# Where SyncE's queue holds the weight loads among the loads of keys, and how ScalarE spreads its page DMAs

### Which function is being tuned?

```python
q, k, v = x @ Wq.T, x @ Wk.T, x @ Wv.T          # 32 query heads, 8 key heads, D = 128
q, k = rope(rmsnorm(q) * q_norm_w), rope(rmsnorm(k) * k_norm_w)
kc, vc = k_cache[block_table], v_cache[block_table]   # 16 pages of 32 keys for each sequence
scores = q @ concat(kc, k).T / sqrt(D), masked by cache_seqlens
x = x + softmax(scores) @ concat(vc, v) @ Wo.T
```

### Which lines change?

The DMAs of weights move within `load_round`: from ahead of the keys of sequence 0 to behind them (`early`), and for part 2 to behind the new values at the end of the round (`late`). ScalarE issues the same 16 pages in steps 0 to 2 of a round, where it took steps 0 to 4.

```diff
-KEYS_AT = {0: range(0, 6), 1: range(6, 10), 2: range(10, 12), 3: range(12, 14), 4: range(14, 16)}
+KEYS_AT = {0: range(0, 6), 1: range(6, 11), 2: range(11, 16)}
...
-            def load_round(m, i, kg, ki, store=True, load=True, landing=()):
+            def load_round(m, i, kg, ki, store=True, load=True, early=(), late=()):
...
                 if store:
                     store_stream(m - 3, i + (TILES - 3))
-                for load_part, g, part in landing:
-                    load_part(g, part)
                 if kg is not None:
                     load_keys(m - 1, kg, ki, 0)
                 if load:
                     load_stream(m - 2, i + (TILES - 2))
                 load_deltas(m - 1)
+                for load_part, g, part in early:
+                    load_part(g, part)
                 for b in range(1, 2) if kg is not None else ():
                     load_keys(m - 1, kg, ki, b)
...
                 load_values(m - 1)
+                for load_part, g, part in late:
+                    load_part(g, part)
...
-            load_round(2, 2, 0, 1, store=False, load=False, landing=((load_output_weights, 0, 1),))
+            load_round(2, 2, 0, 1, store=False, load=False, early=((load_output_weights, 0, 1),))
...
             with sp.Fori(1, GROUPS) as g:
                 load_weights(g, 0)
-                load_round(g * TILES, 0, g - 1, TILES - 1, landing=((load_weights, g, 1), (load_weights, g, 2)))
-                load_round(g * TILES + 1, 1, g, 0, landing=((load_output_weights, g, 0),))
-                load_round(g * TILES + 2, 2, g, 1, landing=((load_output_weights, g, 1),))
+                load_round(g * TILES, 0, g - 1, TILES - 1, early=((load_weights, g, 1),), late=((load_weights, g, 2),))
+                load_round(g * TILES + 1, 1, g, 0, early=((load_output_weights, g, 0),))
+                load_round(g * TILES + 2, 2, g, 1, early=((load_output_weights, g, 1),))
```

### Where does the old version spend its time?

One profiled execution on the slowest core, in us unless ns is written; L12 is line 12 of the kernel. 1 busy time (PEld: TensorE's weight loads), 2 busy tenths in 40 slices (PEclk: granted clock), 3 DMA queues, 4 the chain that ended last, 5 costly groups with the idle time before them and its releaser, 6 DMA issues.

```text
span 1523.7 us, 31475 instructions
## 1 busy us (share of the span) xinstructions
PE 1329.9 (87%) x7602; PEld 1058.8 (69%) x7602; DVE 794.2 (52%) x1522; ACT 638.6 (42%) x1723; POOL 685.8 (45%) x721
## 2 busy tenths in 40 slices
PE   3299999996798999996799899997698999999698
PEld 2177777774676877775577777776576777778565
DVE  7375555553464555554455455555356455555322
ACT  2254444443453444453343444445254344444211
POOL 4174555544244455555145554554055445555400
PEclk9599999998899999998899999999799999999899
DMA  5465665655556666555556555665556556655401
GB/s 206 154 196 163 168 166 163 163 154 168 159 159 163 169 166 163 150 165 173 143 142 172 164 162 159 167 162 153 161 155 182 155 152 165 164 164 147 137 35 55
DMA packets 361478, 238.63 MB, mean 157 GB/s; under 512 B 309761, under 2 KB 314497, under 8 KB 356002
## 3 DMA queue, kind: packets, MB, share of 16 engines
q1 hardware_dynamic: 265154, 154.46, 35.3%
q0 software_dynamic: 24832, 67.27, 15.6%
q10 hardware_dynamic: 71424, 16.28, 4.9%
HBM read 221.05 MB, written 14.68 MB: 155 GB/s over the span
## 4 chain that ended last, share of the span: by engine, by line
PE 66%; SPq 15%; issue 7%; DMA 5%; DVE 3%; ACT 2%; POOL 2%; ACTq 1%; POOLq 0%; DVEq 0%
PE psum L961 15%; PE psum L977 11%; SPq L225 11%; PE psum L946 7%; PE psum L912 5%; PE psum L913 5%; PE psum L914 5%; PE psum L1009 3%; PE psum L1011 3%; PE psum L1010 3%; DMA kT_sb<-kT 2%; PE psum L1021 2%; PE psum L1053 2%; PE psum L979 2%; SPq L221 2%
## 5 line engine op out<-in xcount | busy, mean ns | idle before, releaser
L404 POOL DMA_INDIRECT vv_sb<-v,rows_now_sb x512 | 565.2, 1104 | 228.2 <-issue 123.6
L516 ACT COPY pT_sb<-psum 128x640 f32<-128x640 f32 x256 | 177.1, 692 | 461.4 <-PE psum L946 445.9
L752 DVE CUSTOM_DVE_ANT_0 sc_sb<-psum,mask_sb 128x544 f32<-128x544 f32 x256 | 185.2, 724 | 318.2 <-PE psum L979 298.2
L977 PE MATMUL psum<-kT_sb,qT_sb 128*128 128x512 f32 x512 | 274.9, 619 | 65.5 <-DMA kT_sb<-kT 44.6
L961 PE MATMUL psum<-vv_sb,pT_sb 128*128 128x128 f32 x2048 | 282.2, 281 | 35.3 <-DMA v_new_sb<-v_nat_sb 34.3
L961 PEld LDWEIGHTS psum<-vv_sb,pT_sb 128*128 128x128 f32 x2048 | 252.7, 194 | 46.0 <-issue 36.0
L522 ACT ACTIVATE probs_sb<-sc_sb,bias_sb 128x544 f32<-128x544 f32 x256 | 192.9, 754 | 115.0 <-DVE bias_sb L752 113.1
L374 POOL TENSOR_SCALAR varr_sb<-ssq_sb 128x10 f32<-128x10 f32 x32 | 7.1, 223 | 475.9 <-ACT qrope_sb L475 475.8
L912 PE MATMUL psum<-w_hi_sb,x_hi_sb 128*128 128x512 f32 x384 | 163.1, 425 | 44.0 <-POOL w_lo_sb L389 19.4
L946 PE MATMUL psum<-ident_sb,probs_sb 128*128 128x128 f32 x1280 | 191.3, 281 | 0.0
L979 PEld LDWEIGHTS psum<-kT_new_sb,qT_sb 128*128 128x128 f32 x512 | 99.8, 195 | 127.1 <-issue 127.1
(11 more groups left out here) (116 smaller groups left out, 1713.8 us busy)
## 6 DMA issues: line engine op xcount, KB each, us to landing
kT_sb<-kT SPq DMA_DIRECT2D x1552, 32.0 KB
wq_in_sb<-wq SPq DMA_DIRECT2D x32, 1024.0 KB, 5.2
kT_sb<-kT ACTq DMA_DIRECT2D x496, 32.0 KB
stage_sb<-wqkv SPq DMA_DIRECT2D x10, 1024.0 KB, 5.9
x_in_sb<-xT SPq DMA_DIRECT2D x32, 256.0 KB
stage_sb<-wo SPq DMA_DIRECT2D x8, 1024.0 KB, 5.2
vv_sb<-v,rows_now_sb POOLq DMA_INDIRECT x512
acc_sb<-stream SPq DMA_DIRECT2D x32, 256.0 KB
```

The source lines that it names most:

```text
L404: po.indirect_dma_start(out=vv[:, b, c, :], out_offset=None, in_=t["v"], in_offset=bass.IndirectOffsetOnAxis(ap=rows_now[:, b, c:c + 1], a ...
L516: nc.scalar.copy(pT[:, j % 2, :], psum[:, 512 * PT:512 * PT + PCOLS]).then_inc(s["pt_sb"], 1)
L752: nc.vector.tensor_tensor_reduce(out=sc[:, i % 2, :], in0=psum[:, 512 * SC:512 * SC + KEYS], in1=mask[:, i // GH % 2, :], scale=-SCALE, sc ...
L977: mm(bank(SC).rearrange("p (j k) -> p j k", j=NPP), qT[:, h, b, :], kT[:, b, :, PSIZE * h:PSIZE * (h + 1)], start=True, stop=True)
```

### How fast was the old version?

| | |
|---|---|
| median of 3 runs | 1530.88 us (1527.88 to 1531.25) |
| the profiled execution: its time, its span | 1525.93 us, 1523.7 us |
| mean granted TensorE clock | 0.952 |
| TensorE matmul busy | 1329.9 us (87%) |
| VectorE, ScalarE, GpSimd busy | 794.2, 638.6, 685.8 us (52%, 42%, 45%) |
| key page DMAs of SyncE's and of ScalarE's queue | 1552 and 496, 32 KB each |
| chain that ended last | PE 66%, SPq 15%, issue 7%, DMA 5%, DVE 3%, ACT 2% |

### Faster or slower?

The edit saved 5.9% of the run time.

The kernel takes 1439.17 us (median of 4 runs, 1436.08 to 1440.46) where the kernel before, on the same chip, takes 1529.38 us (1527.03 to 1531.25): a ratio of 0.9408, 95% interval 0.9385 to 0.9431, or 90 us less. The profiled execution took 1440.4 us with a span of 1438.2 us and a mean granted clock of 0.972 (0.952 before).

What follows compares the result with a forecast made beforehand. The prediction took TensorE to bound plain rounds (39.44 us) and SyncE's queue to bound changes of weights. Its sum was 1530.9 - 104 + 7 = 1434 us, between 1421 and 1464 us.

Steps and rivals of the forecast that it cites:

- The main cause: At changes of weights SyncE's queue bounds, part 2's DMA waiting ahead of all keys; nearly all of 104 us goes.
- The cost of a change: From the end of round 6 to that of round 10, one change of weights costs about 34.8 us.
- All five weight DMAs counted: In SyncE's queue, five weight DMAs and short waits of 1 to 3 us fit into the slack over three rounds.
- What the change gives back: At each change of weights 2 to 3 us return, as part 2 lands just before its split in step 2.
- The moved pages: In plain rounds, ScalarE's pages moved to earlier steps should cost or bring nothing that TensorE sees.
- The sum: Over the whole kernel, 1530.9 us less 104 gone at three changes, plus 7 given back, makes 1434 us.

### Why was the prediction right in its main cause and wrong in two of its terms?

**The main cause, right.** The gain of 90 us (1529.38 to 1439.17 us, ratio 0.9408) comes for the most part from the order of SyncE's queue at the three changes of weights. The kernel works in 32 rounds of ten steps each; before the change, a weight DMA that waited for a split (ScalarE and VectorE free the buffer of the weights by it) stood ahead of the keys, and its wait passed on to a queue that needs 34 us to issue the DMAs of a 39.4 us round. With the new order of SyncE's queue alone, and ScalarE's page DMAs as before, the kernel took 1458.66 us against 1533.57 (ratio 0.9503): five sixths of the gain. The same cause shows in reverse: with the last part of the projection weights (part 2) put ahead of two sequences' keys and the rest of the change kept, the first round behind each change, once the long one, grew from about 42 to about 53.6 us, and the kernel took 1473.72 us. The Trainium skill, "DMA: Bandwidth & Descriptors", section "Anatomy of one DMA — SWDGE (gpsimd) path", says that DMA engines don't wait on semaphores and that the wait happens on the issuing sequencer before dispatch. The trace agrees, on SyncE's queue: it stood 145.2 us at its weight DMAs before the change, and 21.6 us after.

**The cost of a change, right but for a little.** The prediction took 34.8 us for each change of weights, from the ends of rounds 6 and 10. By the starts of the rounds the three cost 35.8, 37.5 and 36.3 us; of the first, the missing 1.0 us lies in round 6, where two parts are split already and which the prediction's four rounds left out.

**All five weight DMAs counted, right.** The prediction had part 2 as the worst of the five weight DMAs of a change and let all of them fit into the queue's slack. With part 2 alone moved the kernel took 1494.6 us (ratio 0.977), about 40% of the gain. With the other weight DMAs moved too the ratio was 0.9503, so they, which wait for splits in step 2 or 3, held about three quarters of the rest.

**What the change gives back, mis-sized.** The prediction gave back 2 to 3 us a change, 7 in all, because part 2 lands just before its split, behind five page DMAs. The three changes still cost 11.3, 6.5 and 8.7 us, 26.5 in all. They come from the splits themselves (a copy on ScalarE, then a subtraction on VectorE, to cut each weight into a high and a low half), in all four rounds and not in one. With the splits narrowed to 8 columns and every DMA kept, the kernel took 1413.66 us, and each of these rounds 39.4 us. Why the first change costs more than the others stays open. The chain of the kernel after, in step 3 of round 6, shows how they act:

```profile
329.28 0.64 DVE sc_sb L754
...
330.61 0.19 ACT probs_sb L524
330.80 0.95 ACT w_hi_sb L435
...
331.77 0.07 DVE w_lo_sb L613
...
332.92 0.69 DVE qraw_sb L674
...
335.64 0.72 DVE sc_sb L754
...
336.42 1.12 PE psum L979 x2
```

VectorE's subtraction (L613, 1.23 us in the timeline, of which the chain counts 0.07) waits for ScalarE's copy (L435), which stands behind an exponential (L524). The rope work of the step and the pass over the next scores (L754 at 335.64) come behind that subtraction in VectorE's order, and TensorE can write the scores of the step after only then, at 336.42, after 1.60 us idle. Before the change rounds 6 and 8 already were 1.0 and 1.9 us over; in rounds 7 and 9 the long waits may have hidden what the splits cost, which no run shows. The five pages are a small part at most. With three pages moved from steps 1 and 2 to step 3 the ratio was the same (0.9409); its rounds were 28.3 us over, 6.3 of them new waits for late pages, which leaves 22.0 of the 26.5.

**The moved pages, wrong.** The prediction had ScalarE's move of its page DMAs (the keys of the fourth sequence, sequence 3) from steps 0 to 4 to steps 0 to 2 cost or bring nothing. Between the new order of SyncE's queue alone (0.9503) and the whole change (0.9408) they bring about 1%, some 14 us by the ratios and 19 by the spans of the two traces, and alone on the kernel before 11 us (ratio 0.9929). Of the 14 waits for keys before, 44.6 us in all, only three, of about 10 us each, were SyncE's; with the pages moved alone, three waits and 29.7 us were left. The other 11 were for sequence 3's last pages, which ScalarE issued in step 4 for step 6: eight of them stand in the chain of the kernel before, each behind such a page, which took 3.3 to 5.6 us to land. The prediction put all 44.6 us down to SyncE's queue. That its time for the waits held all the same was luck: the whole change removes both kinds. In plain rounds of the kernel after, the pages move nothing (39.44 us before and after), but for the one plain round of before that waited 1.2 us for such a page; in the kernel with the new queue order and the old pages, four plain rounds took 40.6 to 41.2 us.

**The sum.** Forecast was 104 us gone and 7 given back, 97 us; measured were 90. In the traces, whose spans differ by 85.5 us, the twelve rounds of the changes cost 109.5 us before and 26.5 after, and 4 us more went in rounds 1, 2 and 12. So what is given back was too small by 19.5 us, and it was luck that 5 us more at the changes and 4 us elsewhere made up for nearly half of that.

### What carries over to other kernels?

In a queue that works in order, put each DMA where its condition is already met when the queue gets there. What a wrong place costs goes with the issue time of all that stands behind it: with 11.0 us less of queue behind the same waiting DMA, the long rounds were 11.1 to 11.7 us shorter. Waits for one tile can come from two queues: split their list by length and by step before putting it down to one cause. When long waits go, expect work that they had hidden to show, and price it by shrinking it in the kernel after.

### What did the runs show of the hardware?

- A long wait costs more than itself. In the kernel with part 2 ahead of two sequences' keys each change had one wait of TensorE for new values, 28.3 us in all, and the three rounds were 34.6 us longer than in the kernel after. Behind the first of these waits, of 10.0 us, 10 matmuls of L963 (probabilities by values) took 2.47 us, against 1.12 for the same 10 later in the trace. Three stretches of the kernel before: the end of a wait of 8.5 us and what follows it, then its first 3.3 us of work alone, then a plain round. The columns are the length, the busy time of PE, PEld, DVE, ACT and POOL, the granted clock, the DMA share and GB/s:

```profile
385.00:410.00 25.00, 21.46 (x116) 17.72 (x117) 11.02 (x25) 8.45 (x27) 4.58 (x5) 0.83 0.61 172
387.70:391.00 3.30, 3.10 (x12) 2.96 (x13) 0.00 (x0) 0.00 (x0) 0.00 (x0) 0.50 0.86 232
541.00:580.00 39.00, 38.11 (x229) 30.85 (x227) 21.95 (x44) 18.29 (x52) 20.48 (x22) 1.00 0.61 164
```

  0.50 is the lower of the two levels, 1.2 GHz, 1.00 the upper, 2.4 GHz, and 0.83 a mean of both; the engine had been idle for those 8.5 us before.
- A page DMA of 32 KB costs its queue about 0.52 us from issue to issue, 0.33 of them in the DMA instruction, so 16 pages take over 8 us (8.28 from 353.70 in the kernel before). From 353.7 to 386.0 us there, SyncE's queue issued without a long pause while the DMA engines' share was 0.67.
- How long a page DMA takes to land varies much: 3.29 us in round 7 of the kernel before; 5.47 us with the new queue order alone and 8.80 us with three pages in step 3, both within 6 us of two loads of 1 MB. TensorE waited for all three, 0.64, 2.82 and 2.19 us. That the loads in flight made the difference is likely and not shown by a run.
